# One activation buffer of a 3x3 dynamic convolution, stored in another element order

## The chip, the cores and the metric

The kernel runs on one core of a Trainium2 chip. The time is device time in microseconds for one execution of the whole kernel. A core has a matrix engine (TensorE, PE in the profile), a vector engine (VectorE, DVE), a scalar engine (ScalarE, ACT), a general one (GpSimd, POOL), and a queue that issues DMAs (SyncE, SP). Each engine works through its own instructions in order and they wait for each other through semaphores. SBUF is the memory on the chip with 128 partitions, and PSUM is the matrix engine's result memory, with eight banks of 512 fp32 words in each partition.

## The reference

Eight images of 64 channels x 64 rows x 64 columns go through three stages (token mixing by a dynamic convolution, an attention of low rank with an MLP, and a small mixture of experts). The change touches the first stage alone:

```python
y = relu(bn(einsum('oc,bchw->bohw', conv1_w, x) + conv1_b))        # 64 -> 16 channels, 1x1
wdyn = einsum('ok,bkhw->bohw', conv2_w, y) + conv2_b               # 9 taps for each pixel
patches = unfold3x3(x)                                             # 9 shifted copies
out = einsum('bckhw,bkhw->bchw', patches, wdyn)                    # reshaped to (b, h*w, c)
h = out
h = h + attn(layernorm(h)); h = h + ffn(layernorm(h))
```

## The kernel before, in words

An image is held as [128, 2048]: 64 channels of its upper half on partitions 0 to 63, of its lower half on 64 to 127, and 32 rows x 64 columns along the free axis. A table, `SLOT_ORDER`, lists some 190 steps of several stages in one order (A: dynamic convolution, B: attention, M: MLP, C: experts). The kernel goes through the table once for each slot, and each entry of it works on another image, since stages lag behind each other by whole slots. Every engine issues its part of each step in this same order, so an engine that waits holds back all later steps of its own, those of other stages too. PSUM banks are dealt out by stage; stage A has banks 0 and 1 in turn.

What the dynamic convolution does for one image, with the lines that the profile names:

1. `conv`, four chunks c of 512 positions (8 rows x 64 columns): TensorE adds the bias (L1034) and multiplies the image by `conv_w` (L1036) into one bank. The 16 channels come out six times over, in 96 partitions (two image halves, and copies for a split of fp32 into fp16 parts).
2. ScalarE writes relu of the bank as fp16 to `y16` (L550, named `y` in the profile), 96 partitions x 512.
3. VectorE takes partitions 64 to 95 again: relu(psum) minus what ScalarE has just stored, the low part, back in place to `y16` (L802). Only then is the bank free.
4. `filters`, for the two halves hh and for the four rows r of a group: three TensorE products (L1048), one for each k = 0, 1, 2, over the columns w = k, k+3, ... of every 16-wide column group, into one bank of 108 partitions x 512. In steps of three, 6, 5 and 5 of the 16 places are read; there are 8 row groups g and 4 column groups a, so 192, 160 and 160 columns. VectorE multiplies the bank by a mask and writes it to `wide` (L819; `filt` in the code).
5. `regroup` (L815), `patches` (L1056, evicted by ScalarE at L554) and `involve` (L1073, evicted at L560) form the patches and multiply them by the filters.

The position in `y16` before is row, then column: `n = 64*t + 16*a + w`, with t the row (t = 4g + r), a the column group and w the place inside it. The four steps that touch this order are L550, L802, L1048 and L819.

Of the kernel before, what the change touches and what calls it, by code (L numbers as in the profile page):

```python
# [24 lines left out]
ALU = mybir.AluOpType  # L25
ACT = mybir.ActivationFunctionType
# [3 lines left out]
IMAGES, CH, ROWS, W = 8, 64, 64, 64  # L30
# [3 lines left out]
CW = COLS // CHUNKS  # L34
TPC = HR // CHUNKS
CR, TAPS = 16, 9
PR, PW = 4, 16
PK = (PR + 2) * (PW + 2)
RG, WP = HR // PR, W // PW
# [13 lines left out]
Y_HI_ROWS, Y_LO_ROW, Y_ONE_ROW, Y_ROWS = 96, 64, 96, 99  # L53
# [96 lines left out]
def tower_kernel(nc, A, out):  # L150
    ctx = ExitStack()
    with ctx:
        def sb(name, shape, dt=F32):
            return ctx.enter_context(nc.sbuf_tensor(name, shape, dt))

        def sem(name):
            return ctx.enter_context(nc.semaphore(name))
# [6 lines left out]
        for part, names in ((consts[:, :], CONSTANTS[:KEPT]), (setup, CONSTANTS[KEPT:])):  # L164
            a = 0
# [3 lines left out]
        ident, bandmask, headrows = at["ident"], at["bandmask"][0:PK, :], at["headrows"]  # L169
# [12 lines left out]
        tap_w = sb("tap_w", [Y_ROWS, 2, PR, 3, PR + 2, PW + 2], F16)  # L182
# [16 lines left out]
        y16 = sb("y16", [Y_ROWS, COLS], F16)  # L199
# [22 lines left out]
        filt = [wide[0:PK, hh, :] for hh in range(2)]  # L222
# [13 lines left out]
        psum = ctx.enter_context(nc.psum_tensor("psum", [P, 8, 512], F32))  # L236
# [50 lines left out]
        freed = [sem(f"freed{b}") for b in range(8)]  # L287
        x_in, regrouped = [sem(f"x_in{k}") for k in range(2)], sem("regrouped")
        y_hi = sem("y_hi")
# [49 lines left out]
        def segment(ap):  # L339
            return ap.rearrange("p (t hh c) -> p t hh c", hh=2, c=SEGC)  # L340

        def chunk(ap, c):
            return ap[:, CW * c:CW * c + CW]

# [194 lines left out]
        def _(act):  # L539
# [7 lines left out]

            def conv(im, c):
                b = bank_a.full(act, im, "conv", c)
                act.activation(chunk(y16, c)[0:Y_HI_ROWS], psum[0:Y_HI_ROWS, b, :], ACT.Relu).then_inc(y_hi, 1)  # L550

            def patches(im, g):
                b = bank_a.full(act, im, "patches", g)
# [3 lines left out]
            def involve(im, c):  # L557
                b = bank_a.full(act, im, "involve", c)
                bank_w2.taken(act, before(im, 2), "w2", c)
                act.activation(chunk(h0[im.p], c), psum[:, b, :], ACT.Copy).then_inc(freed[b], 1)  # L560
# [71 lines left out]
            def prepare(im, k):  # L632
                if k == PREP_PARTS - 1:
                    act.wait_ge(prep_dve, PREP_DVE)

            slots(act, {"conv": conv, "patches": patches, "involve": involve, "zt": zt, "logits": logits,
                        "kshift": kshift, "qmax": qmax, "qt": qt, "apply3": apply3, "split2": split2, "split3": split3, "w1": w1, "wi": wi,
                        "e1": e1, "e2": e2},
# [4 lines left out]
        def _(dve):  # L643
# [54 lines left out]
            for hh in range(2):  # L698
# [8 lines left out]
                for r in range(PR):  # L707
                    for k in range(3):
                        a = (3 - k) % 3
# [88 lines left out]
            def conv(im, c):  # L798
                dve.wait_ge(y_hi, CHUNKS * im.i + (c + 1))
                b = bank_a.full(dve, im, "conv", c)  # L800
                lo = chunk(y16, c)[Y_LO_ROW:Y_HI_ROWS]
                dve.scalar_tensor_tensor(lo, psum[Y_LO_ROW:Y_HI_ROWS, b, :], 0.0, lo, ALU.max,  # L802
                                         ALU.subtract).then_inc(freed[b], 1)

            def regroup(im, g):
# [10 lines left out]

            def filters(im, hh, r):
                b = bank_a.full(dve, im, "filters", hh, r)
                dve.tensor_tensor(filt[hh].rearrange("p (g r w) -> p g r w", r=PR, w=W)[:, :, r, :],  # L819
                                  psum[0:PK, b, :].rearrange("p (g w) -> p g w", w=W),  # L820
                                  bandmask[:, :].unsqueeze(1).to_broadcast([PK, RG, W]), ALU.mult).then_inc(freed[b], 1)

            def stats(kind, ap, c):
                for t in range(TPC * c, TPC * c + TPC):
# [132 lines left out]
            def add_ffn(im, c):  # L957
                b = bank_c.full(dve, im, "out", c)
                v = chunk(h1[im.p], c)
                dve.tensor_tensor(v, psum[:, b, :], v, ALU.add).then_inc(freed[b], 1)  # L960

            slots(dve, {"conv": conv, "regroup": regroup, "filters": filters, "stats0": stats0, "scale": scale,
                        "kmax": kmax, "stats2": stats2, "stats3": stats3, "low": low,
                        "kshift": kshift, "qmax": qmax, "qsum": qsum, "pool": pool, "mix": mix, "mixt": mixt, "attend": attend, "apply2": apply2, "split2": split2,
# [5 lines left out]
        def _(pe):  # L970
# [68 lines left out]
            def filters(im, hh, r):  # L1039

                if isinstance(im.i, int) and im.i == 0 and (hh, r) == (0, 0):
                    pe.wait_ge(prep_dve, 3)
                b = bank_a.claim(pe, im, "filters", hh, r,
                                 needs=[("conv", c) for c in range(CHUNKS)] if (hh, r) == (0, 0) else [])
                y = y16[:, :].rearrange("p (g r a w) -> p g r a w", r=PR, a=WP, w=PW)[:, :, r, :, :]
                o = psum[0:PK, b, :].rearrange("p (g a w) -> p g a w", a=WP, w=PW)
                for k in range(3):
                    mm = pe.matmul(o[:, :, :, k::3], tap_w[:, hh, r, k, :, :].rearrange("p i j -> p (i j)"),  # L1048
                                   y[:, :, :, k::3], start=True, stop=True)
                mm.then_inc(filled[b], 1)  # L1050

            def patches(im, g):
# [146 lines left out]
            def ffn_out(im, c):  # L1199
                b = bank_c.claim(pe, im, "out", c, needs=[("e2", s) for s in range(SEGS)])  # L1200
                bias(b, B_FFN, W, TPC)
                for k in range(TPC):
# [3 lines left out]
                mm.then_inc(filled[b], 1)  # L1206

            slots(pe, {"conv": conv, "filters": filters, "patches": patches, "involve": involve, "zt": zt,
                       "logits": logits, "kmax": kmax, "kshift": kshift, "pool": pool, "mix": mix, "mixt": mixt,
                       "qt": qt, "attend": attend, "ft": ft, "z3t": z3t, "w1": w1, "w2": w2, "wi": wi, "e1": e1, "e2": e2,  # L1210
# [46 lines left out]
```

## Time and profile before

| | |
|---|---|
| three timed runs | 770.99, 772.19, 772.80 us (median 772.19) |
| the profiled execution, its own time | 772.22 us |
| its span, first to last instruction | 770.4 us |
| TensorE busy | 666.4 us (87%) |
| VectorE busy | 619.7 us (80%) |
| ScalarE busy | 533.4 us (69%) |
| GpSimd busy | 445.0 us (58%) |
| mean granted clock of TensorE | 0.941 of full |
| chain that ended last | PE 35%, DVE 29%, ACT 14%, POOL 13%, issue 7% of the span |

"Busy" is the time in which an engine has an instruction under way. Matmuls are pipelined, so one's recorded length includes time in which the next is already going through; what it costs in a stream of them is the distance from its start to the next one's. The chain of waits gives this distance, since it follows back, from the last instruction, what each step was released by. A line such as L1048 names a line of the kernel, x3 the number of instructions merged into one row. Windows are given in us from the start of the span.

### The profile page before, as it was taken

Reading aid. Unit: us, or ns where it says so; the run is one execution under the profiler, and the core shown is the slowest. Engines: PE = TensorE matmul, PEld = TensorE weight load, DVE = VectorE, ACT = ScalarE, POOL = GpSimd, SP = SyncE. Lnnn points to the kernel's source line nnn. Section 1 sums busy time; section 2 is a strip of 40 time slices with the busy share of each in tenths; the row PEclk is TensorE's granted clock in tenths of the full one; section 3 lists DMA queues with packets and bytes.
Section 4 is the critical chain, followed back from the end, with each engine's and each line's share of the span. In section 5 each row is a group of like instructions: output and inputs, shape, how many; then the busy total and the mean of one; then the engine's idle time right before and its main releaser. Section 6 shows DMA issues by size and latency. Waiting matters only on the chain.

```text
span 770.4 us, 16903 instructions
## 1 busy us (share of the span) xinstructions
PE 666.4 (87%) x6201; PEld 472.0 (61%) x6201; DVE 619.7 (80%) x1495; ACT 533.4 (69%) x912; POOL 445.0 (58%) x650
## 2 busy tenths in 40 slices
PE   1877774997499999999999999999999878988887
PEld 0455753576367776767676667667866756554534
DVE  6785878898899989999898989988999868785311
ACT  0132301876488988798878897989798868789852
POOL 0057137828981899089918892789368942733300
PEclk9788758999599999999999999999999999999999
DMA  6232009000500052005200430043010300030123
GB/s 88 65 54 63 2 6 161 2 2 1 78 2 9 16 98 51 8 16 85 63 8 16 71 77 9 15 72 77 1 24 15 77 3 20 21 71 22 43 68 69
DMA packets 60982, 31.68 MB, mean 41 GB/s; under 512 B 42660, under 2 KB 55780, under 8 KB 60900
## 3 DMA queue, kind: packets, MB, share of 16 engines
q1 hardware_dynamic: 59424, 30.59, 21.0%
q8 instruction: 50, 0.82, 0.5%
q10 hardware_dynamic: 1476, 0.01, 0.1%
q14 instruction: 32, 0.26, 0.1%
HBM read 20.09 MB, written 10.50 MB: 40 GB/s over the span
## 4 chain that ended last, share of the span: by engine, by line
PE 35%; DVE 29%; ACT 14%; POOL 13%; issue 7%; DMA 1%; ACTq 0%; POOLq 0%; DVEq 0%
POOL st L492 5%; PE psum L1048 4%; DVE bn L825 3%; ACT normed L598 3%; DVE ge_lo L940 3%; PE psum L1196 3%; PE psum L1191 3%; PE psum L1177 3%; PE psum L1140 3%; PE psum L1090 2%; POOL h L523 2%; DVE z L913 2%; DVE y L802 2%; PE psum L1203 2%; DVE zn L836 2%
## 5 line engine op out<-in xcount | busy, mean ns | idle before, releaser
L482 POOL TENSOR_TENSOR st<-bn 128x16 f32<-128x16 f32 x48 | 28.1, 586 | 222.9 <-DVE bn L825 222.3
L492 POOL TENSOR_TENSOR st<-st,neg_half 128x16 f32<-128x16 f32 x48 | 141.9, 2956 | 3.7
L611 ACT ACTIVATE gelu<-psum,b_col 128x512 f32<-128x512 f32 x128 | 84.0, 685 | 18.3 <-PE psum L1164 11.8
L940 DVE TENSOR_TENSOR ge_lo<-gelu,ge_hi 128x1024 f16<-128x1024 f32 x64 | 79.2, 1238 | 9.8 <-ACT ge_hi L616 9.2
L598 ACT ACTIVATE normed<-h,st 128x64 f32<-128x64 f32 x256 | 86.4, 428 | 0.8 <-POOL st L532 0.8
L825 DVE BATCH_NORM_STATS2 bn<-h 128x6 f32<-128x64 f32 x512 | 70.0, 210 | 3.5 <-ACT h L560 3.2
L616 ACT ACTIVATE ge_hi<-gelu 128x1024 f16<-128x1024 f32 x64 | 67.6, 1057 | 6.1 <-ACT gelu L611 0.4
L1196 PE MATMUL psum<-hid_b,ew 128*128 128x512 f32 x128 | 66.8, 606 | 2.8 <-ACT hid_b L624 2.7
L1191 PE MATMUL psum<-hid_a,ew 128*128 128x512 f32 x128 | 66.5, 602 | 0.3 <-ACT hid_a L620 0.3
L554 ACT ACTIVATE xpatch<-psum 108x512 f32<-108x512 f32 x64 | 36.4, 594 | 43.7 <-PE psum L1056 43.4
L1203 PEld LDWEIGHTS psum<-fo_w,hid_c 128*128 128x128 f32 x512 | 61.8, 192 | 0.8
L1203 PE MATMUL psum<-fo_w,hid_c 128*128 128x64 f32 x512 | 60.6, 271 | 0.0
L960 DVE TENSOR_TENSOR h<-psum,h 128x512 f32<-128x512 f32 x32 | 21.9, 687 | 47.0 <-PE psum L1203 46.9
L1177 PE MATMUL psum<-w_hi,ge_hi 128*128 128x64 f16 x512 | 56.8, 195 | 0.5 <-DVE ge_lo L940 0.5
L1177 PE MATMUL psum<-w_lo,ge_hi 128*128 128x64 f16 x512 | 56.8, 195 | 0.0
L1177 PE MATMUL psum<-w_hi,ge_lo 128*128 128x64 f16 x512 | 56.8, 195 | 0.0
L1147 PE MATMUL psum<-ident,sp 128*128 128x128 f16 x512 | 40.4, 224 | 17.6 <-DVE sp L920 15.7
L1177 PEld LDWEIGHTS psum<-w_hi,ge_hi 128*128 128x128 f16 x512 | 48.4, 101 | 11.2 <-issue 5.6
L1163 PE MATMUL psum<-fT,w_hh 128*128 128x512 f16 x128 | 50.4, 394 | 4.8 <-ACT gelu L611 2.8
L624 ACT ACTIVATE hid_b<-psum,ew 128x512 f32<-128x512 f32 x64 | 43.6, 682 | 12.7 <-PE psum L1191 12.7
L629 ACT ACTIVATE hid_c<-psum,ew 128x512 f32<-128x512 f32 x64 | 43.7, 683 | 12.5 <-PE psum L1196 11.9
L1177 PEld LDWEIGHTS psum<-w_lo,ge_hi 128*128 128x128 f16 x512 | 46.7, 99 | 8.8 <-issue 1.5
(208 smaller groups left out, 1866.8 us busy)
## 6 DMA issues: line engine op xcount, KB each, us to landing
ew<-expert_w SPq DMA_DIRECT2D x64, 129.0 KB, 2.1
out<-h SPq DMA_DIRECT2D x64, 128.0 KB, 2.4
xpad<-in_x SPq DMA_DIRECT2D x8, 288.0 KB, 5.3
xpad<-in_x SPq DMA_DIRECT2D x8, 272.0 KB, 4.3
xpad<-in_x SPq DMA_DIRECT2D x8, 256.0 KB, 6.5
expert_w<-sp SPq DMA_DIRECT2D x2, 1024.0 KB, 10.4
xpad<-in_x SPq DMA_DIRECT2D x8, 240.0 KB, 6.5
z3T<-in_constants SPq DMA_DIRECT2D x1, 134.0 KB
```

What stands on the lines that cost most here:

```text
L492: link(pool.tensor_tensor(s[:, 7, :], s[:, 6, :], neg_half[:, 0:HT], ALU.pow))
L598: ins = act.activation(u[:, t - HT * g, :], v[:, t, :], ACT.Identity, scale=s[:, 7, t:t + 1], bias=s[:, 1, t:t + 1])
L611: act.activation(gelu[:, u % 2, f, :], psum[:, b, :], ACT.Gelu, bias=b1_col[:, f:f + 1]).then_inc(freed[b], 1)
L616: act.activation(ge_hi[:, u % 3, :, :], gelu[:, u % 2, :, :], ACT.Copy).then_inc(ge_high, 1)
L629: act.activation(hid_c[:, :, :, SEGC * s:SEGC * s + SEGC], segment(psum[:, b, :]), ACT.Relu, bias=ew[:, s % WE_RING, LAYERS * HID + 1:LAYE ...
L825: ins = dve.bn_stats(bn[kind][:, t, :], ap[:, W * t:W * t + W])
L940: dve.tensor_tensor(ge_lo[:, u % 3, :, :], gelu[:, u % 2, :, :], ge_hi[:, u % 3, :, :], ALU.subtract).then_inc(ge_low, 1)
L1163: pe.matmul(psum[:, b, :], w1_hh[:, f], x, start=True, stop=False)
L1177: mm = pe.matmul(psum[:, b, W * t:W * t + W], g[:, u % 3, f, n:n + P], w[:, f, :], start=False, stop=(f == 1 and g is ge_lo), skip_group_c ...
L1191: pe.matmul(psum[:, b, :], ew[:, s % WE_RING, 0:HID], hid_a[:, s % 2, :], start=True, stop=True).then_inc(filled[b], 1)
L1196: pe.matmul(psum[:, b, :], ew[:, s % WE_RING, HID:2 * HID], hid_b[:, s % 2, :], start=True, stop=True).then_inc(filled[b], 1)
L1203: mm = pe.matmul(psum[:, b, W * k:W * k + W], hid_c[:, TPC * c + k, :, :].rearrange("p hh c -> p (hh c)"), fo_w[:, :], start=False, stop=T ...
```

## The change

`y16` is stored with the place w outermost: `n = 128*w + 4*t + a`. For one w the four column groups of a row lie side by side, and the rows follow each other.

- L550 and L802 get a `y16` access pattern of 32 positions (8 rows x 4 groups) x 16 places, the places innermost: each next element is 128 fp16 elements, 256 bytes, further on. The PSUM side stays in its order.
- L1048 reads, for each place w of its k, 8 row groups x 4 column groups; the four column groups are a run of 4 fp16 elements (8 bytes), the next run is 16 elements further on. Before, it read single elements 3 apart. It writes the bank in the order place, row group, column group: 32 fp32 words in a run for each place, where it wrote single words 3 apart.
- L819 therefore reads the bank with the places innermost, 32 fp32 words (128 bytes) apart, where it read it straight through. It writes `wide` in the order that it had before.

No instruction is added, dropped or moved on any engine, and no wait changes. Sizes and types are the same.

```diff
--- before.py
+++ after.py
@@ -339,6 +339,12 @@
         def segment(ap):
             return ap.rearrange("p (t hh c) -> p t hh c", hh=2, c=SEGC)
 
+        def plain(ap):
+            return ap.rearrange("p (n w) -> p n w", w=PW)
+
+        def turned(ap, c):
+            return ap[:, :].rearrange("p (w n) -> p n w", w=PW)[:, CW // PW * c:CW // PW * (c + 1), :]
+
         def chunk(ap, c):
             return ap[:, CW * c:CW * c + CW]
 
@@ -547,7 +553,7 @@
 
             def conv(im, c):
                 b = bank_a.full(act, im, "conv", c)
-                act.activation(chunk(y16, c)[0:Y_HI_ROWS], psum[0:Y_HI_ROWS, b, :], ACT.Relu).then_inc(y_hi, 1)
+                act.activation(turned(y16, c)[0:Y_HI_ROWS], plain(psum[0:Y_HI_ROWS, b, :]), ACT.Relu).then_inc(y_hi, 1)
 
             def patches(im, g):
                 b = bank_a.full(act, im, "patches", g)
@@ -798,8 +804,8 @@
             def conv(im, c):
                 dve.wait_ge(y_hi, CHUNKS * im.i + (c + 1))
                 b = bank_a.full(dve, im, "conv", c)
-                lo = chunk(y16, c)[Y_LO_ROW:Y_HI_ROWS]
-                dve.scalar_tensor_tensor(lo, psum[Y_LO_ROW:Y_HI_ROWS, b, :], 0.0, lo, ALU.max,
+                lo = turned(y16, c)[Y_LO_ROW:Y_HI_ROWS]
+                dve.scalar_tensor_tensor(lo, plain(psum[Y_LO_ROW:Y_HI_ROWS, b, :]), 0.0, lo, ALU.max,
                                          ALU.subtract).then_inc(freed[b], 1)
 
             def regroup(im, g):
@@ -816,9 +822,10 @@
 
             def filters(im, hh, r):
                 b = bank_a.full(dve, im, "filters", hh, r)
-                dve.tensor_tensor(filt[hh].rearrange("p (g r w) -> p g r w", r=PR, w=W)[:, :, r, :],
-                                  psum[0:PK, b, :].rearrange("p (g w) -> p g w", w=W),
-                                  bandmask[:, :].unsqueeze(1).to_broadcast([PK, RG, W]), ALU.mult).then_inc(freed[b], 1)
+                dve.tensor_tensor(filt[hh].rearrange("p (g r a w) -> p g r a w", r=PR, a=WP, w=PW)[:, :, r, :, :],
+                                  psum[0:PK, b, :].rearrange("p (w g a) -> p g a w", a=WP, w=PW),
+                                  bandmask[:, :].rearrange("p (a w) -> p a w", w=PW).unsqueeze(1)
+                                  .to_broadcast([PK, RG, WP, PW]), ALU.mult).then_inc(freed[b], 1)
 
             def stats(kind, ap, c):
                 for t in range(TPC * c, TPC * c + TPC):
@@ -1042,11 +1049,11 @@
                     pe.wait_ge(prep_dve, 3)
                 b = bank_a.claim(pe, im, "filters", hh, r,
                                  needs=[("conv", c) for c in range(CHUNKS)] if (hh, r) == (0, 0) else [])
-                y = y16[:, :].rearrange("p (g r a w) -> p g r a w", r=PR, a=WP, w=PW)[:, :, r, :, :]
-                o = psum[0:PK, b, :].rearrange("p (g a w) -> p g a w", a=WP, w=PW)
+                y = y16[:, :].rearrange("p (w g r a) -> p w g r a", r=PR, a=WP, w=PW)[:, :, :, r, :]
+                o = psum[0:PK, b, :].rearrange("p (w g a) -> p w g a", a=WP, w=PW)
                 for k in range(3):
-                    mm = pe.matmul(o[:, :, :, k::3], tap_w[:, hh, r, k, :, :].rearrange("p i j -> p (i j)"),
-                                   y[:, :, :, k::3], start=True, stop=True)
+                    mm = pe.matmul(o[:, k::3, :, :], tap_w[:, hh, r, k, :, :].rearrange("p i j -> p (i j)"),
+                                   y[:, k::3, :, :], start=True, stop=True)
                 mm.then_inc(filled[b], 1)
 
             def patches(im, g):
```

What the listing of two engines shows of it, first TensorE at the first tap products (`y` is `y16`; sizes are partitions of the result x its free dimensions). Before:

```order
L1036 MATMUL psum<-xpad,conv_w 96x512
L1048 MATMUL psum<-y,tap_w 108x32x6
L1048 MATMUL psum<-y,tap_w 108x32x5 x2
L1048 MATMUL psum<-y,tap_w 108x32x6
L1048 MATMUL psum<-y,tap_w 108x32x5 x2
```

After:

```order
L1043 MATMUL psum<-xpad,conv_w 96x512
L1055 MATMUL psum<-y,tap_w 108x6x32
L1055 MATMUL psum<-y,tap_w 108x5x32 x2
L1055 MATMUL psum<-y,tap_w 108x6x32
L1055 MATMUL psum<-y,tap_w 108x5x32 x2
```

The rows stand in the same places; only the order of the dimensions is another, and the line numbers are shifted by the new lines. ScalarE's first stores of `y` and what follows them, before:

```order
L550 ACTIVATE y<-psum 96x512 x4
L554 ACTIVATE xpatch<-psum 108x512 x4
L560 ACTIVATE h_0<-psum 128x512 x2
L554 ACTIVATE xpatch<-psum 108x512 x3
L560 ACTIVATE h_0<-psum 128x512
```

and after:

```order
L556 ACTIVATE y<-psum 96x32x16 x4
L560 ACTIVATE xpatch<-psum 108x512 x4
L566 ACTIVATE h_0<-psum 128x512 x2
L560 ACTIVATE xpatch<-psum 108x512 x3
L566 ACTIVATE h_0<-psum 128x512
```

Again nothing has moved.

## Rows read from the trace of the kernel before

**Rows 1.** The page, its first line: busy us (share of the span) xinstructions of each engine
```profile
PE 666.4 (87%) x6201; PEld 472.0 (61%) x6201; DVE 619.7 (80%) x1495; ACT 533.4 (69%) x912; POOL 445.0 (58%) x650
```

**Rows 2.** Busy time per engine and granted clock (PEclk) in stretches of images 0, 1, 4
```profile
core 0: us, PE busy (x) PEld busy (x) DVE busy (x) ACT busy (x) POOL busy (x), PEclk, DMA share, GB/s
29.40:35.00 5.60, 5.60 (x20) 3.26 (x19) 4.49 (x12) 0.00 (x0) 0.00 (x0) 0.50 0.04 8
72.60:76.60 4.00, 4.00 (x18) 3.68 (x18) 2.56 (x5) 1.19 (x2) 1.28 (x1) 0.57 0.00 0
291.00:304.30 13.30, 12.62 (x116) 7.70 (x115) 12.93 (x17) 11.43 (x17) 12.46 (x15) 1.00 0.20 52
304.30:319.00 14.70, 14.70 (x151) 12.31 (x152) 13.99 (x28) 9.90 (x16) 5.16 (x5) 1.00 0.00 1
281.10:359.60 78.50, 76.41 (x768) 55.65 (x768) 71.71 (x173) 66.20 (x115) 55.74 (x81) 1.00 0.22 42
```

**Rows 3.** Chain of waits, 294 to 314 us: start, us, what
```profile
294.72 0.58 DVE y L802
...
298.56 0.69 DVE y L802
...
300.00 0.64 DVE y L802
...
302.71 0.69 DVE y L802
...
304.64 0.22 PE psum L1186
304.86 0.43 PE psum L1048 x3
...
313.77 0.89 PE psum L1048 x6
```

**Rows 4.** The same chain three images later, its first and last
```profile
531.34 0.53 DVE y L802
...
550.39 0.89 PE psum L1048 x6
```

**Rows 5.** VectorE timeline, 310 to 313 us: start, length, line, idle before
```profile
310.85 0.69 DVE L819 TENSOR_TENSOR wide<-psum,consts 108x512 f32<-108x512 f32 x1 [0.33 <-PE psum L1048]
311.73 0.69 DVE L819 TENSOR_TENSOR wide<-psum,consts 108x512 f32<-108x512 f32 x1 [0.18 <-PE psum L1048]
312.59 0.69 DVE L819 TENSOR_TENSOR wide<-psum,consts 108x512 f32<-108x512 f32 x1 [0.18 <-PE psum L1048]
```

**Rows 6.** Groups by form: line, shapes, count, busy us, mean ns, idle before
```profile
L819 DVE TENSOR_TENSOR wide<-psum,consts 108x512 f32<-108x512 f32 x64 | 42.3, 684 | 7.0 <-PE psum L1048 6.8
...
L802 DVE SCALAR_TENSOR_TENSOR y<-psum,y 32x512 f16<-32x512 f32 x32 | 21.9, 688 | 9.8 <-ACT y L550 9.1
...
L915 DVE TENSOR_TENSOR z<-z,st 128x1024 f32<-128x1024 f32 x16 | 19.6, 1224 | 0.6
...
L550 ACT ACTIVATE y<-psum 96x512 f16<-96x512 f32 x32 | 18.6, 582 | 17.6 <-PE psum L1036 17.6
...
L841 DVE TENSOR_REDUCE kmx<-lg 128x32 f32<-128x1024 f32 x8 | 15.4, 1925 | 1.0 <-ACT lg L568 1.0
...
L847 DVE TENSOR_REDUCE qrow<-lg 128x256 f32<-128x1024 f32 x8 | 9.7, 1213 | 0.0
```

**Rows 7.** Chain of waits in image 0
```profile
21.74 0.70 DVE y L802
...
24.93 0.60 ACT y L550
...
25.56 0.70 DVE y L802
...
29.42 5.64 PE psum L1048 x18
```

**Rows 8.** Chain of waits in images 1 and 2
```profile
72.61 1.87 PE psum L1048 x6
...
75.33 1.27 PE psum L1048 x6
...
141.57 0.48 ACT y L550
...
150.47 1.23 DVE wide L819 x2
...
153.70 0.46 PE psum L1048 x3
```

## The prediction

> **What bounds the kernel now.** Read the busy totals first [rows 1]: TensorE is busy for 666 us of the span, VectorE for 620. The totals can't say which of the two is last, so cut one image out and split it [rows 2]. A steady image takes 78.5 us. Its stretch 291 to 304.3 holds the first convolution's four chunks, and VectorE is busy there for 12.93 of 13.3 us. Its stretch 304.3 to 319 holds the eight tap products, and there TensorE is busy throughout and VectorE for 13.99 of 14.7 us. Then read the chain of waits [rows 3]: in the first stretch it passes through VectorE, all four L802 with 2.6 us among them (0.58 + 0.69 + 0.64 + 0.69), in the second through TensorE, where each group of three L1048 is on it with 0.43 us and the last two with 0.89. Three images later the same steps stand at the same lengths [rows 4]. The five images 3 to 7 behave so; images 0 to 2 are read apart. So the kernel swings between two engines, and in the second stretch the other one is only just behind: VectorE's idle time there is three small waits for L1048, 0.33 + 0.18 + 0.18 = 0.69 us [rows 5].
>
> The change moves no instruction: every engine keeps its order, its count and its waits. It changes only how far apart neighbouring elements lie in four places. Each has a price per element.
>
> **L1048, the tap products (64 groups of three).** Now 512 columns in all read fp16 elements 6 bytes apart and write PSUM words 12 bytes apart, and take 0.43 us; L1186 puts 512 columns of fp16 through in 0.22 us, reading and writing runs [rows 3]. Afterwards the reads are runs of 4 and the writes runs of 32. Bounds: 0.43 (nothing gained) and 0.22. I take 0.22, since a run is what both sides of the fast row have. That frees 8 x 0.21 = 1.7 us of TensorE per image, but only 0.69 us of it can be had, because VectorE comes next [rows 5].
>
> **L802, the low half (32 times, VectorE).** It reads y16 and writes it in place, now in runs, afterwards each fp16 element 256 bytes from the last; its PSUM operand stays in order. The trace has one row of just this distance: L841 reduces along fp32 words 256 bytes apart and takes 1925 ns, where L847 reduces as many elements in order in 1213 [rows 6]. That is 712 / 1024 = 0.70 ns more for each element, on a read. For 512 elements it is 0.36 us. The write has no row. If it lies beside the read, L802 goes from 0.69 to 1.05 us; if the two add, to 1.41. I take 1.14 (+0.45), near the lower end: L915 has two operands and a result in SBUF, and its 1224 ns for 1024 elements are L847's 1213 with one operand [rows 6], so streams of this engine do run side by side.
>
> L841 shows 0.70 ns for an element that hops. The Trainium skill, "Vector Engine (DVE) Microarchitecture Reference", section 5.2 "Measured stream behaviour on trn2", has it as a rule: full rate needs runs of at least two neighbouring 4-byte words, and a hop at every element costs about 0.65 cycle on whichever port makes it, read and write only partly adding. Its figure for all three streams hopping is 1.98 ns per column against 1.054; an estimate from that page is 0.93 x 512 = +0.47 us for L802, so the sum would be the same by the page as by the rows. By that rule the change's runs of 4 are made at the price of runs of 1 elsewhere.
>
> **L550, the high half (32 times, ScalarE).** It writes y16 256 bytes apart. No row has ScalarE doing that. Lower bound 0; upper bound L841's whole time per element, 1925 / 1024 x 512 = 0.96 us against 0.58 now, +0.38. I take +0.38, since it is the only row with the distance. In the steady images ScalarE is busy for 11.43 of the 13.3 us [rows 2] and isn't on the chain, so 4 x 0.38 = 1.5 us just fits into its 1.9 of idle time: nothing. If that cover were gone it would cost up to 1.5 us per image.
>
> **L819, the mask (64 times, VectorE).** It writes runs as before, but reads PSUM words 128 bytes apart. Bounds: 0, and +0.36 us by L841's surcharge. No row has a strided PSUM read. The nearest in PSUM is L1048's own write, 512 separate words in 0.43 us, 0.84 ns each [rows 3], which is faster than L819 goes through its elements (684 / 512 = 1.34 ns with its fixed part [rows 6]). So PSUM serves lone words faster than VectorE asks for them, and I take 0.
>
> **The sum.** Images 3 to 7: all four L802 are on the chain [rows 3, 4], +4 x 0.45 = +1.8; the TensorE gain is capped at -0.69; together +1.1, times five is +5.5. Image 0: two L802 and one L550 are on the chain [rows 7], +0.9 and +0.4. Its six groups of L1048 at half clock take 5.64 us, 0.94 each, with VectorE busy for 4.49 of 5.60 us [rows 2]: gain 1.1. Image 1: four groups at about half clock in 3.14 us [rows 2, 8], with two thirds of VectorE's time used: I take a gain of 1.0 of the possible 1.6. Image 2: the chain runs through ScalarE, three of its L550 count, +1.1, and then mostly through L819 [rows 8], with 1.06 us of L1048 on it, of which half goes: -0.5. Total 5.5 + 1.3 - 1.1 - 1.0 + 1.1 - 0.5 = +5.3 us. The profiled execution took 772.22 us (span 770.4), the median of the three timed runs is 772.19, so no correction: **778 us**.
>
> **Rivals.**
> *B. The strided PSUM read costs too.* L819 then gets L841's 0.36 us. It sits in the stretch where VectorE has 0.69 us left [rows 2, 5], so 8 x 0.36 = 2.9 us per image go straight into the time: five times is 14.5, image 2 another 2.9, images 0 and 1, where some idle time absorbs it, about 4. 778 + 21 = 799 us. For it: VectorE's hop price in SBUF exists, and may be its own and not the memory's. Against it: the 0.84 ns write. PSUM took L1048's lone words at 0.84 ns, half the rate of L1186. The Trainium skill, "Advanced Engine Details and Errata", section "PSUM Cachelines", says lines of 8 bytes and wants every two consecutive elements side by side; it is said of matmuls, and read as a rule for any reader it gives this rival.
> *C. The hop costs half as much for 2-byte elements.* L802 +0.22: a steady image gains 0.69 and loses 0.9, five times is +1; the rest comes to about -0.7 (images 0 and 1 gain 1.3 between them, image 2 loses 0.6). 772 us. For it: L841's surcharge was read off 4-byte words and a reduction.
> *D. Faster: the y side costs nothing, and the tap products are what counts.* If the fp16 stores and loads run at full rate at any distance, only the gains stay: -0.69 x 5 = -3.5, -1.1, -1.0, -0.5, 766 us. If VectorE also had room that its idle time doesn't show, up to 1.7 per image, 761. It decides as soon as L802 grows by less than 0.17 us, since then four of them are below 0.69. Against it is L841.
>
> **How the numbers follow.** A 0.53, with 774 to 784 as its own range (L802 between 1.05 and 1.41, L550 hidden or not); B 0.27; C 0.10; D 0.10. The predicted time is A's. B with L802 at its upper end would be 804. The range is 771 to 803: it takes in A, C and most of B, and leaves out D and B's tail. 0.2% of this time, about what can be told from no change, is 1.5 us. Faster 0.10 (D), same 0.10 (most of C, a little of A), slower 0.80.
>
> **What the profile after would show.** L1048 in groups of three at 0.22 to 0.25 us; L802 at 1.05 to 1.41 (0.69 would be D, about 0.9 C); L550 at 0.96; L819 still at 0.684 (1.04 would be B). In a steady image the stretch of the convolution is about 1.8 us longer, that of the tap products up to 0.7 shorter, and VectorE's three waits for L1048 are gone. I am wrong if L819's length moves, if L1048's doesn't, or if L802 is longer and the chain no longer passes through it.

## The result and the profile after

The changed kernel took 835.80 us (median of six runs, 833.46 to 839.38) against 772.23 for the kernel before. The ratio is 1.081, with a 95% interval from 1.078 to 1.085. The forecast was 778 with a range up to 803: the sign was right, the size was not.

Of the page of the changed kernel, the span, the busy times and the chain's share by engine:

```profile
span 837.6 us, 16903 instructions
...
PE 678.4 (81%) x6201; PEld 472.8 (56%) x6201; DVE 678.7 (81%) x1495; ACT 590.3 (70%) x912; POOL 446.0 (53%) x650
...
DVE 36%; PE 35%; ACT 10%; POOL 8%; issue 7%; DMA 3%; ACTq 0%; SPq 0%; DVEq 0%; POOLq 0%
```

TensorE, first in the totals of before [rows 1], now stands level with VectorE, which gained 59 us; ScalarE went from 533.4 to 590.3. The groups by form say where this is (columns as in [rows 6]):

```profile
L808 DVE SCALAR_TENSOR_TENSOR y<-psum,y 32x512 f16<-32x512 f32 x32 | 78.6, 2493 | 21.0 <-ACT y L556 20.5
L556 ACT ACTIVATE y<-psum 96x512 f16<-96x512 f32 x32 | 77.6, 2460 | 21.7 <-PE psum L1043 21.7
...
L825 DVE TENSOR_TENSOR wide<-psum,consts 108x512 f32<-108x512 f32 x64 | 41.6, 686 | 6.4 <-PE psum L1055 5.9
...
L927 DVE TENSOR_TENSOR sp<-z,sp 128x1024 f16<-128x1024 f32 x16 | 28.4, 1774 | 2.0 <-ACT sp L596 1.7
...
L1055 PE MATMUL psum<-y,tap_w 99*108 99x160 f16 x128 | 21.5, 259 | 0.0
```

Two of these rows have not been shown for the kernel before. There they are:

```profile
L920 DVE TENSOR_TENSOR sp<-z,sp 128x1024 f16<-128x1024 f32 x16 | 22.8, 1423 | 0.5 <-ACT sp L590 0.2
...
L1048 PE MATMUL psum<-y,tap_w 99*108 99x160 f16 x128 | 31.6, 347 | 0.0
```

L808 is the old L802, L556 the old L550, L825 the old L819, L1055 the old L1048, L927 the old L920. The two steps that store `y16` stand at 2.49 and 2.46 us instead of 0.69 and 0.58 [rows 6]. That is 32 x 1.81 = 58 us more on VectorE and 32 x 1.88 = 60 us more on ScalarE. The mask step, with its PSUM reads 128 bytes apart, stayed at 0.686. The tap products are shorter, 259 ns for 347. One step that the change doesn't touch grew as well: L927, a step of another stage on VectorE, by 0.35 us in the mean, 5.6 us in all. The chain of a steady image shows what the products cost in a stream:

```profile
325.52 2.43 ACT y L556
...
327.97 1.40 DVE y L808
...
331.20 1.79 DVE sp L927
...
334.84 2.48 DVE y L808
...
338.07 0.64 DVE y L808
...
342.58 2.47 DVE y L808
...
345.92 0.38 PE psum L1192
...
346.51 0.23 PE psum L1055 x3
...
347.38 0.43 PE psum L1055 x3
```

A group of three L1055 is on the chain with 0.23 us, where it was 0.43 [rows 3], and the second one with 0.43 again, though its instructions are the same: between 347.3 and 350.2 us TensorE's granted clock was 0.50. The chain is now through the stores of `y16`: 2.43 + 1.40 + 2.48 + 0.64 + 2.47 = 9.4 us of them, where it was 2.6. The windows of the two stretches, to be laid beside [rows 2]:

```profile
core 0: us, PE busy (x) PEld busy (x) DVE busy (x) ACT busy (x) POOL busy (x), PEclk, DMA share, GB/s
323.50:345.90 22.40, 15.62 (x114) 8.90 (x113) 21.14 (x16) 19.39 (x18) 16.15 (x18) 0.85 0.12 31
345.90:361.50 15.60, 15.58 (x155) 12.50 (x156) 14.41 (x29) 9.75 (x16) 1.90 (x1) 0.89 0.00 1
324.99:412.70 87.71, 79.58 (x770) 56.71 (x768) 79.98 (x173) 73.63 (x115) 56.05 (x81) 0.94 0.20 38
```

The stretch of the first convolution is 22.4 us instead of 13.3. Of the 9.1 us more, the four L808 have 4 x 1.81 = 7.2. One L927 has about 1.2: it took 2.45 us in this image, where the same one took 1.22 before. VectorE's idle time has 0.9 (22.40 - 21.14 = 1.26 us against 0.37). In the four images from this one on, the longer of the two L927 runs while GpSimd works on `zn` (L512) and the shorter one doesn't; whether that is why it is longer was not tried.

In this stretch TensorE is busy for 15.6 us only and its granted clock is 0.85, a mixture of its two levels of 2.4 and 1.2 GHz. In the stretch of the tap products the clock is 0.67 for the first 5.1 us and 1.00 from there on; before it was 1.00 throughout. The two windows don't end at the same step, so 15.6 us can't be set against 14.7. From its first step, L1185 (L1192 after), to the start of TensorE's next L1196 (L1203 after) it is 14.45 us before and 14.47 after; to the start of VectorE's L841 (L848 after) it is 15.2 and 15.6. So the shorter products gained nothing there. An estimate fits this: 5.1 us at 0.67 lose 1.7 us, as much as the eight groups could gain (8 x 0.21). One image takes 87.7 us instead of 78.5. Five such images make 46 us. In image 0 the chain passes the stores too, and these are its times there and at a patch step of image 1:

```profile
26.06 4.73 ACT y L556 x2
30.81 2.52 DVE y L808
...
33.47 1.07 PE psum L1055 x6
...
93.11 0.45 PE psum L1063 x4
```

The chain reaches image 0's tap products at 33.5 us (26.4 before), and image 1's first patch step behind them, L1063 (the old L1056), at 93.1 (79.7 before); that makes 13 us for images 0 and 1. The span grew by 67.2 us, which leaves about 8 for image 2.

### The profile page after: what moved, and what is told of

Read it like the earlier page. It is cut to its first block, busy times and chain, and to the rows that moved or that the text cites. A ratio compares the mean times of both kernels' runs of the same rounds, so it can differ in the third digit from the quotient of the medians.

```text
span 837.6 us, 16903 instructions
## 1 busy us (share of the span) xinstructions
PE 678.4 (81%) x6201; PEld 472.8 (56%) x6201; DVE 678.7 (81%) x1495; ACT 590.3 (70%) x912; POOL 446.0 (53%) x650
## 4 chain that ended last, share of the span: by engine, by line
DVE 36%; PE 35%; ACT 10%; POOL 8%; issue 7%; DMA 3%; ACTq 0%; SPq 0%; DVEq 0%; POOLq 0%
DVE y L808 6%; PE psum L1210 5%; DVE ge_lo L947 5%; DVE bn L832 4%; PE psum L1203 4%; ACT y L556 4%; PE psum L1198 3%; POOL st L498 3%; DVE wide L825 3%; PE psum L1147 3%; DMA expert_w<-gelu 2%; PE psum L1184 2%; DVE kmx L848 2%; PE psum L1032 1%; DVE z3T L942 1%
## 5 line engine op out<-in xcount | busy, mean ns | idle before, releaser
L617 ACT ACTIVATE gelu<-psum,b_col 128x512 f32<-128x512 f32 x128 | 88.0, 714 | 21.5 <-PE psum L1171 16.6
L808 DVE SCALAR_TENSOR_TENSOR y<-psum,y 32x512 f16<-32x512 f32 x32 | 78.6, 2493 | 21.0 <-ACT y L556 20.5
L556 ACT ACTIVATE y<-psum 96x512 f16<-96x512 f32 x32 | 77.6, 2460 | 21.7 <-PE psum L1043 21.7
L525 POOL TENSOR_TENSOR z<-zn,st 128x1024 f32<-128x1024 f32 x16 | 31.3, 1955 | 78.6 <-DVE zn L843 78.6
L1203 PE MATMUL psum<-hid_b,ew 128*128 128x512 f32 x128 | 66.8, 606 | 2.8 <-ACT hid_b L630 2.7
L1170 PE MATMUL psum<-fT,w_hh 128*128 128x512 f16 x128 | 52.8, 412 | 14.9 <-ACT gelu L617 12.3
L1154 PE MATMUL psum<-ident,sp 128*128 128x128 f16 x512 | 42.4, 230 | 20.1 <-DVE sp L927 17.7
```

The lines of the kernel that those rows point to most:

```text
L556: act.activation(turned(y16, c)[0:Y_HI_ROWS], plain(psum[0:Y_HI_ROWS, b, :]), ACT.Relu).then_inc(y_hi, 1)
L617: act.activation(gelu[:, u % 2, f, :], psum[:, b, :], ACT.Gelu, bias=b1_col[:, f:f + 1]).then_inc(freed[b], 1)
L808: dve.scalar_tensor_tensor(lo, plain(psum[Y_LO_ROW:Y_HI_ROWS, b, :]), 0.0, lo, ALU.max, ALU.subtract).then_inc(freed[b], 1)
L1203: pe.matmul(psum[:, b, :], ew[:, s % WE_RING, HID:2 * HID], hid_b[:, s % 2, :], start=True, stop=True).then_inc(filled[b], 1)
```

## The experiments

The theory after seeing this profile: the lone 2-byte stores make the whole loss, and the prediction had priced them by a row of 4-byte reads. The rivals are these: the distance of 256 bytes, a power of two, is the trouble; any lone store is; the new order costs in some way that the two steps don't show. In the edits below, `...` and comments stand for what is left out. Each ratio is to runs of the kernel before made beside that experiment (their medians were 771.01 to 774.82 us), so times of two experiments can differ by a few us for that alone.

**The same order, walked the other way.** Everything of the change stays, but the two stores go place by place: runs of 32 fp16 elements into `y16`, and the hop (64 bytes) is on the PSUM side.

```diff
-act.activation(turned(y16, c)[0:Y_HI_ROWS], plain(psum[0:Y_HI_ROWS, b, :]), ACT.Relu)...
+act.activation(walked(y16, c)[0:Y_HI_ROWS], crossed(psum[0:Y_HI_ROWS, b, :]), ACT.Relu)...
+# crossed: ap.rearrange("p (n w) -> p w n", w=PW)
+# walked:  y16 as "p (w n) -> p w n", 32 positions of chunk c   (the same in L802)
```

> The changed order of y16, with both stores walked the other way: place outermost, the 32 positions of a chunk innermost, so that ScalarE and VectorE write (and VectorE reads) y16 in runs of 32 fp16 elements and take the hop, 64 bytes, on the PSUM side. Theory (the whole loss is the lone stores; PSUM hops are free): L550's step back to about 0.58 to 0.62 us, L802's to 0.69, the tap products stay at 0.22, and the time is at or below before: 765 to 771 us, the 0.69 us of VectorE idle time per image being all that can be had. Rival (the order itself costs, by the products' reads or by something that the stores don't show): above 775. Rival (PSUM reads 64 bytes apart cost): both steps at about 1 us, 780.

767.58 us (12 runs), ratio to the kernel before 0.9885 [0.9849, 0.9921]: faster than both kernels, by 1.2% against the one before. Its groups by form:

```profile
L831 DVE TENSOR_TENSOR wide<-psum,consts 108x512 f32<-108x512 f32 x64 | 41.0, 682 | 0.9 <-PE psum L1061 0.8
...
L814 DVE SCALAR_TENSOR_TENSOR y<-psum,y 32x512 f16<-32x512 f32 x32 | 21.9, 688 | 13.6 <-ACT y L562 12.9
...
L1061 PE MATMUL psum<-y,tap_w 99*108 99x160 f16 x128 | 20.2, 248 | 0.0
...
L562 ACT ACTIVATE y<-psum 96x512 f16<-96x512 f32 x32 | 18.6, 582 | 18.7 <-PE psum L1049 18.7
```

Both stores are at their old length, and the products' gain is kept (248 ns against 347). So the order itself is good and the loss of 68 us is in how the two steps walked it. Its chain, from one image's first L814 to the next one's:

```profile
298.08 0.57 DVE y L814
...
313.18 1.84 DVE wide L831 x4
...
375.17 0.53 DVE y L814
```

L831, the mask, is the step that ends last here now, four of them in one row; none of the products is on the chain, where all eight groups were before [rows 3]. This is the "VectorE comes next" of the prediction.

**Another pitch.** The places 264 bytes apart instead of 256.

```diff
-y16 = sb("y16", [Y_ROWS, COLS], F16)
+y16 = sb("y16", [Y_ROWS, PW * Y_PITCH], F16)      # Y_PITCH = COLS // PW + 4; L1055 reads at this pitch too
```

> The changed kernel with the places 132 instead of 128 elements apart (264 bytes instead of 256). Theory 'lone half word': nothing changes, both stores stay at 2.4 to 2.5 us and the time near 836. Rival 'pitch': both stores fall to about 1 us and the time to about 785.

838.57 us (2 runs), ratio 1.084 [1.078, 1.090]. The stores of this kernel:

```profile
L809 DVE SCALAR_TENSOR_TENSOR y<-psum,y 32x512 f16<-32x512 f32 x32 | 79.5, 2518 | 20.2 <-ACT y L557 19.6
L557 ACT ACTIVATE y<-psum 96x512 f16<-96x512 f32 x32 | 77.3, 2435 | 22.8 <-PE psum L1044 22.8
```

Nothing has moved. The rival of the power of two is out.

**The patterns by themselves.** Test instructions behind the last step of the kernel before: 512 elements from PSUM, four times each, every one waiting for the one before.

```diff
+for _ in range(4): ...act.activation(probe(z16, [[1, 32], [128, 16]]), probe(psum[:, 0, :], [[16, 32], [1, 16]]), ACT.Copy)
...
+for _ in range(4): ...dve.tensor_copy(probe(zn16, [[1, 32], [128, 16]]), probe(psum[:, 1, :], [[16, 32], [1, 16]]))
```

> The kernel before, with test instructions behind its last step: ScalarE, and after it VectorE, each store 512 elements from PSUM four times in each of 17 patterns (fp16 and fp32, neighbouring elements 2 to 512 bytes apart, alone or in pairs or fours), each waiting for the one before; then patterns of reads. Measured so far: both stores took 2.46 and 2.49 us with fp16 elements 256 bytes apart, and 2.44 and 2.52 at 264 bytes, so a special distance is out. Theory 'half words': a 2-byte store that leaves the word half written is what costs; then fp16 is near 2.4 us at every distance of 4 bytes and up, fp32 at 256 bytes under 1.1 us, and pairs of fp16 at 256 bytes as cheap as fp32. Rival 'any lone store': fp32 at 256 bytes is as slow as fp16. Strided PSUM reads: as long as straight ones.

ScalarE's groups by form; the distances are, from L655 on, fp16 2, 4, 8 and 16 bytes, L661 256 bytes, L665 pairs of fp16 and 256 bytes to the next pair, L670 fp32 256 bytes, L673 fp32 in a run from PSUM words 128 bytes apart:

```profile
L661 ACT ACTIVATE z<-psum 128x512 f16<-128x512 f32 x4 | 9.8, 2446 | 0.1
...
L658 ACT ACTIVATE z<-psum 128x512 f16<-128x512 f32 x4 | 9.7, 2432 | 0.1
...
L657 ACT ACTIVATE z<-psum 128x512 f16<-128x512 f32 x4 | 5.2, 1310 | 0.1
...
L670 ACT ACTIVATE z<-psum 128x512 f32<-128x512 f32 x4 | 4.1, 1027 | 0.1
...
L656 ACT ACTIVATE z<-psum 128x512 f16<-128x512 f32 x4 | 3.0, 746 | 0.1
...
L665 ACT ACTIVATE z<-psum 128x512 f16<-128x512 f32 x4 | 2.4, 599 | 0.1
L673 ACT ACTIVATE z<-psum 128x512 f32<-128x512 f32 x4 | 2.4, 597 | 0.1
...
L655 ACT ACTIVATE z<-psum 128x512 f16<-128x512 f32 x4 | 2.4, 595 | 0.1
```

And VectorE's: L1002 fp16 in a run, L1009 fp16 256 bytes apart, L1014 pairs, L1021 fp32 256 bytes apart; L1003 and L1010 read fp16 in a run and 256 bytes apart, L1025 reads PSUM 128 bytes apart (straight: 691).

```profile
L1009 DVE CAST zn<-psum 128x512 f16<-128x512 f32 x4 | 9.7, 2432 | 0.1
...
L1021 DVE COPY zn<-psum 128x512 f32<-128x512 f32 x4 | 4.1, 1014 | 0.1
L1010 DVE TENSOR_TENSOR wide<-zn,psum 128x512 f32<-128x512 f16 x4 | 4.0, 1008 | 0.1
...
L1014 DVE CAST zn<-psum 128x512 f16<-128x512 f32 x4 | 2.8, 692 | 0.1
...
L1025 DVE COPY wide<-psum 128x512 f32<-128x512 f32 x4 | 2.8, 691 | 0.1
L1002 DVE CAST zn<-psum 128x512 f16<-128x512 f32 x4 | 2.8, 691 | 99.4 <-ACT z L673 99.3
L1003 DVE TENSOR_TENSOR wide<-zn,psum 128x512 f32<-128x512 f16 x4 | 2.7, 686 | 0.1
```

The two engines agree within 3% on every store of lone fp16 elements, and of fp32 elements 128 bytes apart or more. On ScalarE, against 595 ns in a run, 512 fp16 elements cost 0.15 us more at 4 bytes, 0.72 at 8 and 1.84 at 16; from there the distance no longer matters. Two of them side by side cost nothing (599). Lone 4-byte elements 256 bytes apart cost 0.43 us, less than a quarter. Size and distance both count: at 8 bytes fp32 words took 620 ns and fp16 elements 1310.

The theory of this run holds in part. fp32 at 256 bytes stayed under 1.1 us, but fp16 was expected near 2.4 us at every distance from 4 bytes up, and it was 0.75 at 4 bytes and 1.31 at 8. Pairs of fp16 were expected as cheap as fp32 and are cheaper (599 against 1027 ns). So a half-written word alone doesn't explain the prices; what the memory does inside was not tried, nor whether a pair is cheap because it fills a word or because its elements are neighbours. The strided PSUM read costs nothing on either engine.

**One store at a time.** The changed kernel with ScalarE's store in runs and VectorE's by single elements, and the reverse.

```diff
-act.activation(turned(y16, c)..., plain(psum...), ACT.Relu)
+act.activation(walked(y16, c)..., crossed(psum...), ACT.Relu)      # first kernel: only this
...
-lo = turned(y16, c)[Y_LO_ROW:Y_HI_ROWS]
+lo = walked(y16, c)[Y_LO_ROW:Y_HI_ROWS]                            # second kernel: only this
```

> The changed kernel with ScalarE's store of y16 walked in runs, VectorE's still by lone elements 256 bytes apart. Between the walked version (767.6) and the changed kernel (835.8) lie 68 us. Theory (VectorE has no room, ScalarE has a part of its added time covered): VectorE's hops alone cost the larger part, 32 x 1.8 = 58 us at most, of which some hides where VectorE waited: 767.6 + 45 = 812. Rival (the two stores are a chain, ScalarE's first and then VectorE's, each with the same share): 802. Rival (either alone holds the bank so long that the other is hidden): 830.

824.88 us (4 runs), ratio 1.065 [1.058, 1.073]. VectorE's store:

```profile
L814 DVE SCALAR_TENSOR_TENSOR y<-psum,y 32x512 f16<-32x512 f32 x32 | 78.1, 2503 | 6.3 <-ACT y L562 5.6
```

> The changed kernel with VectorE's low half read and stored in runs, ScalarE's store still by lone elements 256 bytes apart. Theory (ScalarE's added time is partly covered by its idle time of 1.9 us in the stretch of the convolution, out of 7.5 us added per image): 767.6 + 20 to 25 = about 790. Rival (equal shares): 802. Rival (either alone holds the bank long enough): 830.

806.62 us (4 runs), ratio 1.042 [1.034, 1.049]. ScalarE's store, and then what waited for it (us in total, times, longest):

```profile
L562 ACT ACTIVATE y<-psum 96x512 f16<-96x512 f32 x32 | 77.4, 2458 | 12.3 <-PE psum L1049 12.3
```

```profile
DVE y L814 <- ACT y L562: 53.5, 25, 4.5
```

Against the walked version (767.6), VectorE's lone stores alone cost 57.3 us, and they add 32 x 1.81 = 58 us of work: all of it goes into the time. ScalarE's alone cost 39.0 us for 60 of work. Both together cost 68.2, so on top of VectorE's, ScalarE's cost 10.9 only. These are differences of medians; by the ratios they are 59, 41 and 72 us, and the interval of the first alone is some 6 us to either side. Both expectations were too low (812 and 790): ScalarE's cover was smaller than thought when it is alone, and VectorE had none. The rival by which one store hides the other (830) is near for VectorE's (824.9) and far for ScalarE's (806.6): behind VectorE's stores most of ScalarE's added time is hidden, and not the other way round. The wait row says why ScalarE's is not hidden when it is alone: in the second kernel VectorE stands idle for 53.5 us until the high half is stored, since it needs it for the low half, and everything behind L802 on VectorE stands with it. In the walked version it was 12.9 us, so 40.6 us of waits were added, about what the time lost.

**ScalarE's store in pairs.** The walked version, but ScalarE stores two neighbouring elements and hops 256 bytes.

```diff
-act.activation(walked(y16, c)..., crossed(psum...), ACT.Relu)
+act.activation(hopped(y16, c)..., paired(psum...), ACT.Relu)
+# both "p (... n e w) -> p n w e" with e=2 innermost
```

> The walked version (767.6 us) with ScalarE's store alone walked otherwise: two neighbouring fp16 elements (4 bytes), then 256 bytes on, 256 hops for 512 elements. The same store by single elements made 806.6 us with 2.46 us each. From the test instructions (0.60 us for pairs 256 bytes apart): ScalarE's store 0.58 to 0.60, time 767 to 768. Rival (in the kernel the hop itself counts): half of the added time, about 1.5 us each, time 780 to 787.

762.22 us (6 runs), ratio 0.9866 [0.9839, 0.9893], which overlaps the walked version's. Its store:

```profile
L568 ACT ACTIVATE y<-psum 96x512 f16<-96x512 f32 x32 | 19.2, 598 | 19.1 <-PE psum L1055 19.1
```

256 hops of 256 bytes cost 16 ns in all, 512 of them cost 1.88 us. A price for each hop would have made half of the 1.88. So the distance costs nothing when two elements stand together.

**Which side made the tap products slow.** Three kernels. First `y16` and its stores as before, and only the products and the mask walked place by place: reads of single elements 32 bytes apart, PSUM in runs.

```diff
-y = y16[:, :].rearrange("p (g r a w) -> p g r a w", r=PR, a=WP, w=PW)[:, :, r, :, :]
-o = psum[0:PK, b, :].rearrange("p (g a w) -> p g a w", a=WP, w=PW)
+y = y16[:, :].rearrange("p (g r a w) -> p w g r a", r=PR, a=WP, w=PW)[:, :, :, r, :]   # products and mask as in the changed kernel
+o = psum[0:PK, b, :].rearrange("p (w g a) -> p w g a", a=WP, w=PW)
```

> y16 as before, stores as before; only the products are walked place by place: each reads lone fp16 elements 32 bytes apart and writes PSUM in runs of 32 words; the mask step reads PSUM 128 bytes apart as in the changed kernel. It tells whether the products were slow for their reads or their writes. If their PSUM writes 12 bytes apart were the cause: 0.22 us for a group of three, and the time as in the walked version, 765 to 771. If the reads matter: 0.43 us or more for a group, since now they are 32 bytes apart instead of 6, and the time is 772 or up to 785.

795.56 us (6 runs), ratio 1.029 [1.025, 1.033], more than the 785 that was expected at most. Its first group on the chain of one image:

```profile
317.05 0.87 PE psum L1049 x3
```

0.87 us for a group, and all eight are on the chain at that price: reads count, and 32 bytes apart is twice as slow as all that stood there before. Second, the walked version with PSUM written by single words 64 bytes apart, in the old bank order:

```diff
-o = psum[0:PK, b, :].rearrange("p (w g a) -> p w g a", a=WP, w=PW)
+o = psum[0:PK, b, :].rearrange("p (g a w) -> p w g a", a=WP, w=PW)    # and the mask step as before
```

> The walked version (767.6 us, products 0.22), but the products write PSUM lone words, 64 bytes apart, in the bank order of the kernel before, and the mask step reads it straight, as before. Products with reads of lone fp16 elements 32 bytes apart and writes in runs took 0.87 us for a group of three; before, 6 bytes apart, 0.43. Theory (only the moving reads matter, PSUM takes lone words at full rate): 0.22 us for a group, time 767 to 769. Rival (the lone PSUM words were the 0.43 of before): 0.43 or more, time 772 and up.

772.63 us (10 runs), ratio 0.9975 [0.9941, 1.0010]:

```profile
305.76 0.44 PE psum L1060 x3
```

0.44: lone PSUM words are enough to make the products as slow as they were. The theory for this run fell. Third, `y16` read 6 bytes apart as before and PSUM written straight, 192, 160 and 160 columns behind each other (the columns reach the mask step in another place, so the taps are not the reference's):

```diff
-mm = pe.matmul(o[:, :, :, k::3], ..., y[:, :, :, k::3], start=True, stop=True)
+mm = pe.matmul(psum[0:PK, b, u:v].rearrange("p (g a w) -> p g a w", g=RG, a=WP), ..., y[:, :, :, k::3], ...)
+# (u, v) = (0, 192), (192, 352), (352, 512)
```

> The kernel before, with one difference: the three tap products of a group write their 192, 160 and 160 columns one behind the other into the bank, so that PSUM is written straight, while y16 is read 6 bytes apart as before (the columns land in other places than the mask step expects, so the taps are not the reference's; every length is as it was). With y16 read in runs of 4 and PSUM written word by word the products took 0.43 us for a group, as before; with y16 read 32 bytes apart and PSUM written in runs 0.87. Theory (the PSUM writes alone were the 0.43 of before, and reads 6 bytes apart run at full rate): 0.22, time about 767. Rival (reads 6 bytes apart cost as much as the writes): still 0.43, time about 773. In between: a read price of its own.

770.22 us (11 runs), ratio 0.9981 [0.9960, 1.0003]:

```profile
312.05 0.33 PE psum L1047 x3
```

0.33: the in-between case. The four prices of a group of 512 columns are then 0.22 (runs on both sides), 0.33 (reads 6 bytes apart, straight writes), 0.44 (reads in runs of 4, lone writes) and 0.87 (reads 32 bytes apart, writes in runs). Before, with reads 6 bytes apart and lone writes, it was 0.43, the larger of 0.33 and 0.44 and not the sum of what each adds to 0.22 (0.55). That is the one combination of a slow read with a slow write that was run. This kernel's time does not differ from before beyond its interval, though 767 was expected for 0.22; 0.1 us per group is 0.8 us per image, and why none of it arrived was not followed up.

## Why the prediction was right or wrong

**What bounds the kernel: right.** The chain passed through all four L802 of a steady image, and VectorE's lone stores, put in alone, went into the time in full as far as the noise lets one tell (57 or 59 us for 58 of work).

**L1048: right.** 0.22 was taken, 0.23 came, and a single change on either side (0.33, 0.44) would not have given it.

**L819: right.** PSUM reads at a distance cost nothing (0.686 against 0.684, and 691 ns for both patterns alone). Rival B falls. TensorE's own writes are another matter: with lone PSUM words a group took 0.44 us, with runs 0.22.

**L802: the mechanism was right, the term was four times too small.** This is the step that failed. +0.45 us was taken, between ends of 0.36 and 0.72, and 1.81 came. The price was read off L841, a read of 4-byte words. They are 128 bytes apart and not 256, as the prediction says: `lg` has 32 fp32 words for each row that L841 steps over. That misreading did no harm, since test reads of fp32 took 1014 ns at 128 bytes and 1016 at 256. For reads the price was right, for 2-byte elements too: 1008 against 686 ns, 0.63 ns for each, where L841 had given 0.70 [rows 6]. It was carried to the write, which has another: 2432 against 691 ns, 3.4 ns for each. The read then hides almost wholly beneath the write, since L808 with both takes 2493. The text said itself that the write had no row, and then bounded it by the read's price from above. That bound had no ground: the highest row of another kind is not an upper end. With 4-byte stores it would have held (1014 against 691 ns, 0.63 ns each). The Trainium skill's rule in "Vector Engine (DVE) Microarchitecture Reference", section 5.2 "Measured stream behaviour on trn2", is about 0.65 cycle for each element on whichever port hops, measured on 4-byte words; at the 1.04 ns that it gives for a column that is, as an estimate, 0.68 ns. The 0.63 ns of the 4-byte stores and of the reads agree with it. The prediction applied it to 2-byte stores, where the measurement is 3.4 ns, and the measurement decides.

**L550: the same, and the cover was gone.** +0.38 was the stated upper bound, +1.88 came. With 4 x 1.88 = 7.5 us per image against 1.9 us of idle time it could not be hidden. Its own case of the cover gone, 1.5 us per image and so 7.5 in five, would have gone beyond the 784 that it gave for L550 "hidden or not". The prediction also looked for cover in ScalarE's idle time alone, while VectorE waits for each store by a semaphore: 53.5 us of such waits in the kernel with ScalarE's hops only, 12.9 with neither.

**The sum.** With the measured sizes the same sum would have had 4 x 1.81 = 7.2 us per steady image from L802 instead of 1.8, and up to 7.5 from L550 beside it; 9.2 were measured (87.7 - 78.5), of which L927, which no term covers, has about 1.2. It also left out TensorE's clock. TensorE stood idle for 6.8 of the 22.4 us of the longer convolution stretch, and its clock was 0.85 there and 0.67 in the first 5.1 us of the tap products, against 1.00 in both stretches before. So the stretch of the tap products was as long as before and not up to 0.7 us shorter.

**Rival D had the right size for a kernel that was not the one forecast.** It put the pure gain at 766 us. The walked version, which has the gains and not the lone stores, measured 767.58, or 763 by its ratio. Its gain by the ratio is 8.9 us, with an interval from 6 to 12, against the 6.1 summed there. One image takes 77.1 us from one first L814 on its chain to the next (298.08 to 375.17), where it was 78.4 (L802 at 294.72 and at 373.15). That is 1.3 us and not 0.69: the cap was read off the marked waits alone.

## What to carry to other kernels

A change of layout moves a hop from one operand to another, so price the hop for each engine, each memory, reads and writes apart, and each element size. Here it was free on a PSUM read of VectorE or ScalarE, 0.6 ns per element on VectorE's SBUF read, 0.6 (VectorE) to 0.8 (ScalarE) on a 4-byte SBUF write 128 bytes or more from the last, and 3.4 to 3.7 ns on a lone 2-byte SBUF write 16 bytes or more from the last. When a copy from PSUM reorders data, let it hop on the PSUM side and write SBUF in runs; the same layout was then 1.2% faster instead of 8% slower. A pattern that no row shows is better tried with a handful of instructions behind the kernel's end than bounded by the nearest row.

## What the hardware showed that was not expected

- Stores of lone fp16 elements: 595 ns for 512 in a run, 746 at 4 bytes, 1310 at 8, 2432 at 16, 2446 at 256 (ScalarE). VectorE has 2432 at 256. Pairs at 256 bytes take 599 and 692.
- The length hardly depends on the partitions: ScalarE takes 2460 ns for 96 (L556) and 2446 for 128 (test), VectorE 2493 for 32 (L808, which also reads) and 2432 for 128 (test).
- A group of 512 fp16 columns took TensorE 0.22, 0.33, 0.44 or 0.87 us by its access patterns. In the one case with a slow read and a slow write the larger price counted, with PSUM words 12 and 64 bytes apart at the same 0.43 to 0.44.
